# One-hot tables in the order of their products, transposes between the up and down products, row numbers copied by VectorE, another prologue

**Trace summary.** How to read it: one execution, slowest core, us unless ns; L and a number is a source line. 1 busy time by engine, 2 the same in 40 slices (tenths; PEclk the granted TensorE clock), 3 DMA queues, 4 the chain that set the end, 5 groups by cost and what they waited for, 6 DMA issues and landing times.

```text
span 1428.7 us, 23191 instructions
## 1 busy us (share of the span) xinstructions
PE 1200.1 (84%) x7363; PEld 729.2 (51%) x7363; DVE 1076.9 (75%) x1742; ACT 742.4 (52%) x1213; POOL 700.1 (49%) x431
## 2 busy tenths in 40 slices
PE   5777777777776776599999999999998898898985
PEld 1212222222221232277774478777776777677763
DVE  3789998999999999767871147667767776777773
ACT  5644734474457353352221036666666676666662
POOL 0656664566466856302441046555554544444442
PEclk8789898989798999879997699999999999999998
DMA  3500410142014200333462048888898998889873
GB/s 112 234 17 0 176 75 31 59 169 82 31 45 163 101 30 0 129 127 60 74 182 30 0 75 252 252 258 249 243 264 252 280 268 268 260 272 277 264 248 45
DMA packets 56568, 212.61 MB, mean 149 GB/s; under 512 B 7728, under 2 KB 7856, under 8 KB 45504
## 3 DMA queue, kind: packets, MB, share of 16 engines
q1 hardware_dynamic: 33920, 160.53, 32.8%
q0 software_dynamic: 22304, 49.82, 16.8%
q10 hardware_dynamic: 288, 1.57, 0.3%
HBM read 173.62 MB, written 38.27 MB: 148 GB/s over the span
## 4 chain that ended last, share of the span: by engine, by line
PE 43%; DVE 22%; issue 13%; DMA 12%; ACT 5%; POOL 2%; DVEq 2%; POOLq 0%; ACTq 0%; SPq 0%
PE pu L1054 21%; DVE dA L1198 11%; PE py L1067 8%; DMA out<-yb,dest 7%; PE yp L992 5%; DVE hc L1207 4%; DMA xg<-rows_dram,source 4%; PE pr L1106 3%; DVE u L1153 2%; PE tp L1076 2%; POOL out L659 2%; DVE stat L1135 1%; PE pp L912 1%; DVE yb L1300 1%; ACT dA L773 1%
## 5 line engine op out<-in xcount | busy, mean ns | idle before, releaser
L1054 PE MATMUL pu<-xT,up_hl 128*128 128x256 f16 (+3 forms) x4608 | 460.9, 263 | 1.4 <-ACT xT L859 1.3
L992 PE MATMUL yp<-hc,ident 128*128 128x512 f32 x512 | 315.4, 718 | 151.3 <-DVE hc L1207 151.0
L1054 PEld LDWEIGHTS pu<-xT,up_hl 128*128 128x128 f16 (+1 forms) x4608 | 422.0, 108 | 32.7 <-issue 2.6
L659 POOL DMA_INDIRECT out<-yb,dest x111 | 225.2, 2029 | 419.6 <-DVE yb L1300 348.9
L577 POOL TENSOR_TENSOR dBu<-du,Bb 128x1024 f32<-128x1024 f32 x128 | 300.9, 2352 | 188.4 <-DVE dA L1198 188.1
L1198 DVE TENSOR_TENSOR_SCAN dA<-dA,dBu 128x512 f32<-128x512 f32 x256 | 310.5, 1218 | 38.1 <-ACT dA L773 37.9
L992 PEld LDWEIGHTS yp<-hc,ident 128*128 128x128 f32 x512 | 88.1, 210 | 358.8 <-DVE hc L1207 345.5
L773 ACT ACTIVATE dA<-delta,negA 128x512 f32<-128x512 f32 x256 | 171.1, 686 | 143.0 <-DVE hc L1207 142.5
L1067 PE MATMUL py<-dn_hl,a_hl 128*128 128x512 f16 (+1 forms) x999 | 226.2, 379 | 0.0
L1269 DVE SCALAR_TENSOR_TENSOR up_hl<-up_raw,up_hl 128x704 f16<-128x704 f32 x200 | 177.5, 889 | 61.6 <-ACT up_hl L833 61.2
L1207 DVE TENSOR_TENSOR hc<-dA,Cb 128x512 f32<-128x512 f32 x256 | 170.9, 673 | 0.0
(11 more groups left out here) (175 smaller groups left out, 867.1 us busy)
## 6 DMA issues: line engine op xcount, KB each, us to landing
up_raw<-in_upT SPq DMA_DIRECT2D x50, 1408.0 KB, 6.3
dn_raw<-in_downA SPq DMA_DIRECT2D x50, 512.0 KB, 5.5
Bb<-bc_dram SPq DMA_DIRECT2D x16, 1024.0 KB, 4.7
Cb<-bc_dram SPq DMA_DIRECT2D x16, 1024.0 KB, 4.7
dn_raw<-in_downB SPq DMA_DIRECT2D x50, 192.0 KB, 6.4
out<-xs SPq DMA_DIRECT2D x16, 256.0 KB, 2.0
rows_dram<-row SPq DMA_DIRECT2D x16, 256.0 KB, 2.1
xg<-rows_dram SPq DMA_DIRECT2D x8, 512.0 KB, 4.5
```

Of the source, the lines that this page charges most:

```text
L659: pool.indirect_dma_start(out=out[:, :], out_offset=bass.IndirectOffsetOnAxis(ap=dest[:, b.s, t:t + 1], axis=0), in_=yb[:, b.s, t, :], in_ ...
L992: pe.matmul(yp[n % 2][:], ident[:], hc[:, r, :], start=False, stop=False, skip_group_check=True).then_inc(sum_done, 1)
L1054: mm = pe.matmul(pu[c][0:m, half * TB:half * TB + b.w], up_hl[:, b.s, w, k, half * I + at:half * I + at + m], xT[:, b.x, v * KT + k, 0:b.w ...
```

**Old kernel.**

| what | value |
|---|---|
| time, median of 3 | 1431.91 us (1427.72 to 1432.3) |
| the profiled execution: its own time | 1430.46 us, span 1428.7 us |
| TensorE busy | 1200.1 us (84%) |
| VectorE busy | 1076.9 us (75%) |
| scan, 42.6 to 590 us: VectorE busy | 524 of 547 us |
| turns of the shared expert, 630 to 900 us: TensorE busy | 270.0 of 270 us |
| routed, 900 to 1050 us: TensorE busy, DMA share | 149.5 of 150 us, 0.88 |
| routed, 1050 to 1428 us: TensorE busy, DMA share | 329.6 of 378 us, 0.83 |
| TensorE waiting for gathered rows, 1050 to 1400 us | 32.1 us in 19 waits |
| VectorE's scaling of one result tile (L1300) | 744 ns |

**Task.**

```python
x = x + swap(ssm(ctx, layernorm(x)))       # 4 batches of 512 tokens, 512 channels
#   u = silu(conv4(in_proj @ ctx) + b);  dt, B, C = x_proj @ u
#   delta = softplus(dt_proj @ dt + b);  state = state*exp(delta*A) + delta*u*B
#   y = (sum_n state*C + D*u) * silu(layernorm(x))
xt = layernorm(x)                          # 2048 tokens
scores = softmax(xt @ gate_w.T)            # 16 experts in 4 groups, best 2 groups, best 4 experts
for e in range(16):
    out += cw[:, e] * (swiglu(xt @ up[e].T) @ down[e].T)
out += swiglu(xt @ shared_up.T) @ shared_down.T
x = x + out
```

**Patch.** In the two one-hot tables the index of the product is now the outer axis, so each product reads whole lines. In a turn the transposes of `after` stand between `up(nxt)` and `down(cur)`, and ScalarE copies them at the end of its turn. The row numbers of `after` are copied by VectorE at the start of its turn, not by GpSimd. In the prologue the small weights are split in two groups with a semaphore each, the moments come before the convolutions and the silu of z between those of u; and ScalarE is told to load a table that holds both exp and ln.

```diff
--- before.py
+++ after.py
@@ -53,6 +53,7 @@
 RANK_AT = 2
 INVERT_AT = 10
 WS = 64.0
+EXP_LN = "natural_log_exp_and_others"
 IC = [(c * P, min(P, I - c * P)) for c in range(-(-I // P))]
 NC = len(IC)
 
@@ -246,8 +247,8 @@
         xg = sb("xg", [P, 2, BT, RW], F16)
         inverse_mem = ExitStack()
         count_up = inverse_mem.enter_context(nc.sbuf_tensor("count_up", [P, P], BF16))
-        in_line = inverse_mem.enter_context(nc.sbuf_tensor("in_line", [P, P, KTN], BF16))
-        in_tile = inverse_mem.enter_context(nc.sbuf_tensor("in_tile", [P, NV, MAXT, KTN], BF16))
+        in_line = inverse_mem.enter_context(nc.sbuf_tensor("in_line", [P, KTN, P], BF16))
+        in_tile = inverse_mem.enter_context(nc.sbuf_tensor("in_tile", [P, KTN, NV, MAXT], BF16))
         inverse_mem.close()
 
         def pb(name, shape=(P, 512), dt=F32):
@@ -262,6 +263,7 @@
 
         inp_in = sem("inp_in")
         w_in = sem("w_in")
+        cw_in = sem("cw_in")
         ctx_in = sem("ctx_in")
         x_in = sem("x_in")
         ident_ok = sem("ident_ok")
@@ -425,9 +427,9 @@
         @block.sync
         def _(sp):
             sp.dma_start(inp_w[:], in_projT).then_inc(inp_in, 16)
-            for dst, src in ((xp_w[:], x_projT), (dt_w[:], dt_projT), (taps[:], conv_w),
-                             (cbias[:], conv_b), (dtbias[:], dt_b), (alog[:], A_log), (Dcol[:], D),
-                             (gate_w[:], gateT)):
+            for dst, src in ((taps[:], conv_w), (cbias[:], conv_b), (alog[:], A_log), (Dcol[:], D)):
+                sp.dma_start(dst, src).then_inc(cw_in, 16)
+            for dst, src in ((xp_w[:], x_projT), (dt_w[:], dt_projT), (dtbias[:], dt_b), (gate_w[:], gateT)):
                 sp.dma_start(dst, src).then_inc(w_in, 16)
             def broadcast(b):
 
@@ -636,10 +638,7 @@
 
             def gather(b):
 
-                if isinstance(b.n, int) and b.n == NSB:
-                    pool.wait_ge(slots_ready, 1)
                 pool.wait_ge(tr_done, b.q - b.bt_prev)
-                pool.tensor_copy(source[:, b.s, 0:b.bt], tok_of[:, bass.ds(b.m - BT * NSB, b.bt)]).then_inc(source_ok, 1)
                 pool.wait_ge(source_ok, b.n - (NSB - 1))
                 pool.sem_inc(gather_turns, 1)
                 for t in range(b.bt):
@@ -679,9 +678,10 @@
 
         @block.scalar
         def _(act):
+            act.preload_act_table_set(EXP_LN)
             act.dma_start(ctxs[:], ctxT[0]).then_inc(ctx_in, 16)
             act.dma_start(xs[:, 0], x[0]).then_inc(x_in, 16)
-            act.wait_ge(w_in, 16 * 8)
+            act.wait_ge(cw_in, 16 * 4)
             act.activation(alog[:], alog[:], ACT.Exp).then_inc(act_const, 1)
 
 
@@ -706,10 +706,10 @@
                 act.wait_ge(conv_done, e + 1)
                 act.activation(u[:, 0, e], u[:, 0, e], ACT.Silu).then_inc(u_ready if e == ET - 1 else u_first, 1)
 
-            def silu_z(b):
+            def silu_z(b, tiles=range(ET)):
 
                 act.wait_ge(norm_ok, max(1, 2 * b))
-                for e in range(ET):
+                for e in tiles:
                     act.activation(sz[:, b % 2, e, :], xs[:, b % 2, e, :], ACT.Silu, bias=nmr[:, e:e + 1],
                                    scale=rstd[:, e:e + 1]).then_inc(sz_ready, 1)
 
@@ -811,11 +813,15 @@
 
             for e in range(ET):
                 conv_in(0, e, 2)
-                if e:
+                if 0 < e < ET - 1:
                     silu_first(e - 1)
+            silu_z(0, range(0, 2))
+            silu_first(ET - 2)
+            silu_z(0, range(2, ET))
             silu_first(ET - 1)
-            silu_z(0)
             copy_xdbl(0)
+            act.preload_act_table_set(EXP_LN)
+            act.wait_ge(w_in, 16 * 4)
             step_in(0, 0, 2)
             step_exp(0, 0, 1)
             step_log(0, 0, 1)
@@ -865,8 +871,6 @@
                 split = after is not None and after.new_w
                 if nxt.new_w:
                     hi_dn(nxt)
-                if after is not None and after.turned:
-                    take_xT(after)
                 if split:
                     hi_up(after, 0)
                 for c in range(NC):
@@ -874,6 +878,8 @@
                     if split:
                         hi_up(after, c + 1)
                     hi_a(nxt, c)
+                if after is not None and after.turned:
+                    take_xT(after)
 
 
             scan_over(act)
@@ -1026,7 +1032,7 @@
             pe.wait_ge(ctx_in, 16)
             for e in range(ET):
                 in_proj(0, e, 2)
-            pe.wait_ge(w_in, 16 * 8)
+            pe.wait_ge(w_in, 16 * 4)
             pe.wait_ge(xin_ready, ET - 1)
             x_proj(0, range(ET))
             for e in range(ET):
@@ -1077,10 +1083,10 @@
                     mm.then_inc(tr_done, 1)
 
             def turn(cur, nxt, after):
+                if nxt:
+                    up(nxt)
                 if after is not None and after.turned:
                     turn_xg(after)
-                if nxt:
-                    up(nxt)
                 down(cur)
 
             scan_over(pe)
@@ -1101,9 +1107,9 @@
 
                     pe.wait_ge(split_ready, 1)
                     pe.wait_ge(rank_read, 1)
-                    values = in_tile[:].rearrange("p v a k -> p (v a) k")
+                    values = in_tile[:].rearrange("p k v a -> p k (v a)")
                     for k in range(KTN):
-                        mm = pe.matmul(pr[:, 0:NV * MAXT], in_line[:, :, k], values[:, :, k], start=(k == 0),
+                        mm = pe.matmul(pr[:, 0:NV * MAXT], in_line[:, k, :], values[:, k, :], start=(k == 0),
                                        stop=(k == KTN - 1))
                     mm.then_inc(inv_done, 1)
 
@@ -1121,6 +1127,19 @@
                 dve.wait_ge(chain, steps[0])
 
             dve.memset(xin[:, :, 0:TAPS - 1], 0.0).then_inc(dve_const, 1)
+
+            def moments(b):
+
+                for c in range(LC):
+                    ins = dve.bn_stats(stat[:, c, :], xs[:, b % 2, c, :])
+                link(ins)
+                for c in range(LC):
+                    ins = dve.bn_aggr(mv[:, c, :], stat[:, c, :])
+                link(ins)
+                dve.tensor_scalar(veps[:], mv[:, :, 1], EPS, None, ALU.add).then_inc(ln_var, 1)
+
+            dve.wait_ge(x_in, 16)
+            moments(0)
             dve.wait_ge(act_const, 1)
             dve.tensor_scalar(negA[:], alog[:], -1.0, None, ALU.mult).then_inc(dve_const, 1)
             dve.wait_ge(ident_ok, 1)
@@ -1128,16 +1147,6 @@
                 ins = dve.tensor_scalar(Ddiag[:, e, :], ident[:], Dcol[:, e:e + 1], None, ALU.mult)
             ins.then_inc(dve_const, 1)
             dve.wait_ge(dve_const, 3)
-
-            def moments(b):
-
-                for c in range(LC):
-                    ins = dve.bn_stats(stat[:, c, :], xs[:, b % 2, c, :])
-                link(ins)
-                for c in range(LC):
-                    ins = dve.bn_aggr(mv[:, c, :], stat[:, c, :])
-                link(ins)
-                dve.tensor_scalar(veps[:], mv[:, :, 1], EPS, None, ALU.add).then_inc(ln_var, 1)
 
             def norm_scale(n):
 
@@ -1253,12 +1262,9 @@
 
 
             conv(0, 0, 2)
-            conv(0, 1, 2)
-            dve.wait_ge(x_in, 16)
-            moments(0)
-            conv(0, 2, 2)
-            conv(0, 3, 2)
             norm_scale(0)
+            for e in range(1, ET):
+                conv(0, e, 2)
             for b in range(NB):
                 for e in range(ET):
                     scan(b, e)
@@ -1292,6 +1298,11 @@
                 dve.tensor_tensor(a_hl[0:m, b.s, 1, c, 0:b.w], a32[0:m, c, 0:b.w], a_hl[0:m, b.s, 0, c, 0:b.w],
                                   ALU.subtract).then_inc(a_lo, 1)
 
+            def point(b):
+
+                dve.wait_ge(tr_done, b.q - b.bt_prev)
+                dve.tensor_copy(source[:, b.s, 0:b.bt], tok_of[:, bass.ds(b.m - BT * NSB, b.bt)]).then_inc(source_ok, 1)
+
             def weigh_y(b):
                 wait(dve, y_added, b.t_prev * 16)
                 dve.tensor_copy(dest[:, b.s, 0:b.bt], meta[:, bass.ds(b.m, b.bt), 1])
@@ -1301,6 +1312,8 @@
                                       None, ALU.mult).then_inc(y_ok, 1)
 
             def turn(cur, nxt, after):
+                if after is not None and after.routed:
+                    point(after)
                 if nxt:
                     split = after is not None and after.new_w
                     if nxt.new_w:
@@ -1454,23 +1467,22 @@
 
             def route_tiles():
 
-                link(dve.tensor_tensor(in_tile[:, 0], rows3(count_up[:, 0:MAXT], KTN), cols3(tile_of[:], MAXT),
+                link(dve.tensor_tensor(in_tile[:, :, 0], cols3(count_up[:, 0:MAXT], KTN), rows3(tile_of[:], MAXT),
                                        ALU.is_equal))
 
             def route_lines(half):
 
-                lines = slice(half * (P // 2), (half + 1) * (P // 2))
```

(20 more changed lines are left out.)

**After the run.** The edit cost 8.5% of the run time.

The changed kernel takes 1554.41 us (median of 4, 1547.87 to 1556.57) where the kernel before takes 1432.11: 1.0851 times as long, with an interval of 1.081 to 1.0892. The prediction was 1438 us with a range up to 1464.

| stage | before, us | after, us | difference | forecast |
|---|---|---|---|---|
| start to first up product (the scan) | 618.5 | 612.2 | -6.3 | -13 |
| first up product to the 64 products | 145.8 | 157.6 | +11.9 | +4 |
| the 64 products | 44.8 | 10.9 | -33.9 | -34 |
| turns 11 to 13 | 37.3 | 36.1 | -1.2 | 0 |
| turns 14 to 29 (256 rows each) | 202.6 | 240.5 | +37.9 | +12 |

What follows compares the result with a forecast made beforehand. Three stages with different limits: routing on TensorE's 64 products, the scan's start behind ScalarE, routed turns on gathers. Terms -34 + 4 - 13 + 37 + 12 = +6 us gave 1438 us, range 1402 to 1464.

Steps and rivals of the forecast that it cites:

- The mechanism of the prediction: Routed turns: row numbers copied after VectorE weighs the previous block, so no gather before about 2 us; up product fills only 4.18.
- the pair of turns: Routed turns: a pair becomes about 24 us instead of 21.8; 17 pairs, +37 us.
- the landing of the rows 8.9 us into the turn: Routed turns: two gathers, 1.6 us between issues and 5.3 us to land, have rows there about 8.9 us in.
- The price of 5.3 us to landing: Routed turns: time assumed for a gather to land, within the 8.9 us until rows are there.
- The turns of 256 rows: Big routed turns, with 8 us of up product: some 0.8 us lost each, +12 us in 15 turns.
- The other way that the prediction named: Gathers without additions queued ahead land in about 4 us; pairs lose 1 us, big turns nothing; about 1407 us.
- The products: Routing, TensorE: the 64 products inverting the slot table go from 44.99 us to about 11, -34 us.
- The one-hot tables: Routing, VectorE: four weighings of 2.78 us may take twice as long, mostly hidden behind the products, +4 us.
- The scan: Scan: one table for exp and ln, an earlier start and less ScalarE holdup at batch ends, -13 us.
- The 6.8 us at the start: Scan: first recurrence, at 42.60 us before, gains about 6 us from one exp and ln table and the earlier start.
- The 7 us at the batch ends: Scan: some 7 us more gained at the batch ends, where ScalarE holds VectorE up.

**Why the kernel became slower, and where the prediction failed.**

**Main cause.** The gather of a routed block was put behind the result of the block before. VectorE copies the row numbers at the start of its turn, which in its order is behind `weigh_y` of the block before (the scaling of its result), and that waits for the down product. So in every routed turn TensorE's own down product, the weighing, the copy, the gathers, the transposes and the next down product form one chain that nothing overlaps but the up product. With that one copy given back to GpSimd the kernel took 1385.05 us instead of 1554.41, and with the copy left on VectorE but done a turn earlier 1371.91. Both are faster than the kernel before (1432.11, and 1428.89 beside these runs). TensorE's waits for gathered rows in the 17 pairs of turns, one of 256 rows and one of 128, are 123.6 us in the changed kernel and 32.1 before, and these pairs take 115.9 us longer (495.6 against 379.7); the 16 turns of 256 rows before them take 37.9 us longer.

**The mechanism of the prediction was right, its sizes were not.** It said that a gather can't start before about 2 us into the turn (measured 1.8: down product done at 1143.8, first gather at 1145.65), and that the small up product is too short to hide it (4.19 us against rows that land after 12.2). It then put the pair of turns at 24 us; it is 29.2 (495.6 over 17, with the end). The step that failed is the landing of the rows 8.9 us into the turn, and with it a term that the prediction put at nothing without a reason: the work behind the wait was taken to cost the same as before. In one turn of a pair, read from the trace, 3.3 us are the rows: the issues lie 2.25 us apart instead of 1.6, and the last gather lands after 8.1 us instead of 5.3. And 2.3 us are the transposes and the down product, 7.3 us instead of 5, behind a wait of 7.98 us, at a granted clock of 0.67 where undisturbed stretches have 1.00. The price of 5.3 us to landing was taken from a kernel in which loads, gathers and additions were spread over the whole turn at a DMA share near 0.87. In the changed kernel loads and gathers start together, and the share goes between 0.94 and 0.4. With three quarters of the up weights' loads left out the gathers landed in 5.3 us, and the kernel took 1513.95 us. So this sharing explains about 42 of the 105 us by which the routed turns exceed the forecast. The rest is read from the traces and was not tried by itself: in that run the work behind the wait still took 7.2 us instead of 5 and the issues still lay 2.26 us apart instead of 1.6; 17 times 2.9 us are an estimated 49 us, and 45.8 were left in the pairs.

The turns of 256 rows were put at 0.8 us more each, +12 us, and came to +37.9. There the gathers did land as priced (5.2 us, median), but the two issues of a turn lay 2.24 us apart in nearly all of them, instead of 1.6. TensorE waited 28.4 us in 14 turns, 2.0 us in each, and behind the longer of these waits the transposes took up to 1.89 us instead of 1.06.

**The other way that the prediction named went the wrong direction.** It held that gathers without additions ahead of them land in about 4 us. In the pairs they took 7.8 us (median), and 5.3 with three quarters of the up weights' load left out, so what ran beside them mattered. No run changed the order of the additions alone.

**The products: right.** The 64 products that invert the slot table went from 44.99 us to 11.03, 0.17 us a product, where about 11 was forecast.

**The one-hot tables: the price was right, the place of ScalarE's copies was left out, +11.9 us for +4.** The weighings do take twice as long (2.78 to 5.42 us), and the forecast of 4 us for what the products don't hide was right. With the transposes and ScalarE's copies of them put back to their old places and the new tables kept, TensorE waited once, 2.42 us, in front of an up product that then took 9.69 us instead of 8.02: 4.1 us. In the changed kernel it waited 7.6 us in three places and two such products took 9.69 us: 10.9 us. The difference, 6.8 us, is a term that the prediction didn't have: the change moved ScalarE's copy of the transposed rows behind the gating, the gating waits for VectorE, and the next up product needs that copy at once. The transposes and the copies were put back together, so the two are not told apart. These are readings of one execution each; the last 1 us of the 11.9 stays open. The Trainium skill, "VectorE: DVE Perf Modes", What auto-detection actually checks, says that the doubled rate of a two-source operation wants every tensor 16-bit with step 1 or -1; the trace agrees: all three tensors are 16-bit in both kernels, and with a step of 0 in one of them 2.78 us became 5.42.

**The scan: mis-sized, -6.3 us for -13.** The 6.8 us at the start came (first recurrence at 35.76 us instead of 42.60; about 6 were forecast). The 7 us at the batch ends did not: table loads went from 27 to 16, some 14 us of ScalarE's time, but VectorE's waits for ScalarE behind the start fell only from 19.6 to 18.3 us, and a new wait of 2.0 us for GpSimd took that back. By these waits the loads taken out stood mostly where VectorE was not waiting. The Trainium skill, "ScalarE: Activation LUTs", Table sets: the hidden batching unit, names one set that holds both ln and exp; the trace agrees, since no load stands between them any more.

**What to carry to other kernels.**

Moving a small copy to another engine moves it into that engine's order: look at what the instruction in front of it waits for, and ask how long before its use a transfer must start. A prefetch fed by an operation that waits for the last result is no prefetch; with the same copy on the same engine a turn earlier, the kernel was 4% faster than before instead of 8.5% slower. The same holds for ScalarE's copies of the transposed rows, which stand behind the gating now and, together with the transposes' new place, cost 6.8 us in the stage of the tables. And a latency read from a steady pipeline is no price for a pipeline in which everything starts at once: add the contention of what is released at the same moment, and the clock behind the wait.

**What was not expected of the hardware.**

GpSimd's issue of an indirect transfer takes longer beside VectorE's work. One addition that was issued 0.2 us after VectorE began to multiply 16-bit tables for 10.75 us took 11.96 us to issue, where others take 1.54, and ended 1.4 us behind VectorE. In the turns of the pairs a gather's issue takes 1.95 us beside VectorE's split of weights, and 1.02 us at 818.75 us, where VectorE is idle. The Trainium skill, "SBUF — State Buffer", SBUF: two separate sides, says that the two engines share one port pair, and that whichever starts first holds it for the whole instruction, an operation of VectorE with two inputs in SBUF only against an operation of GpSimd that reads SBUF. The trace agrees as far as these durations go, since the multiplications have two inputs in SBUF and the issue has its row numbers there; no run here separates the port from other causes.
